# Routed experts: half of the passes on rows sorted by expert, the other half dense

## The diff under test

Passes 0 and 1 (first half of the rows, loop 1) and 6 and 7 (second half, loop 2) stay dense. Passes 2 and 3, then 4 and 5, become two rounds on sorted rows. For a round of 8 tiles VectorE and a counting product of TensorE give each of the 2 x 1024 row and expert pairs a place, every expert's share rounded up to blocks of 128 rows, 23 blocks at most. GpSimd scatters the normed rows to DRAM by 16 indirect transfers, SyncE loads them back in order, and TensorE transposes, multiplies with the expert that it has read into a register, transposes the hidden part and multiplies again, two blocks at a time. SyncE stores the results, GpSimd gathers them by 16 indirect transfers, and VectorE mixes two rows for each row. The buffers for sorted rows are filled with zeros once, in the first attention. `z` moves to a buffer of the attention, and the second layer is cut into two scopes for its semaphores.

```diff
+            for rows in g.sorted_x:
+                blocks = rows.rearrange("(p j) d -> p j d", p=P)
+                zeros = g.fill[:, 0, 0:2 * P].bitcast(F32).unsqueeze(1).to_broadcast([P, NBLK, P])
+                sp.dma_start(blocks, zeros).then_inc(g.slots_zeroed, 16)
+            sp.wait_ge(g.slots_zeroed, 16 * 2)
...
+GT = 8
+NBLK = 2 * GT + NEX - 1
+NPAIR = (NBLK + 1) // 2
+FAR = 4096.0
+YRING = 4
...
-        z = t("z", [P, NT, P])
+        z = g.xn
...
+        xb = t("xb", [P, NBLK, P])
+        xp = xs[:, 1, :, :].rearrange("p a (b c) -> p a b c", b=2)
+        hb, hbt = ht[:, 1, :, :], ht[:, 2, :, :]
+        yb = ht[:, 0, :, :].rearrange("p a (b d) -> p (a b) d", d=P)
+        back = g.xt[:, :].rearrange("p (i j d) -> p i j d", i=GT, j=2)
...
+        UNITS = ((0, (0, 1)), (1, (2, 3)), (2, (4, 5)), (3, (6,)), (4, (7,)))
+        unit_of = {n: u for u, ns in UNITS for n in ns}
+        chunks = dict(UNITS)
...
+            def count(r):
+                pe.wait_ge(picked, r + 1)
+                if r == 0:
+                    pe.wait_ge(const_set, 2)
+                else:
+                    pe.wait_ge(slots_ready, r)
+                    pe.wait_ge(experts_ready, r)
+                m, at = picks[:, :, :].rearrange("p i e -> p (i e)"), 128
+                mm(ps[:, 7, at:at + 72], lower[:, :], m, True, False)
+                for k in range(1, GT + 1):
+                    last = mm(ps[:, 7, at + NEX * k:at + 72], g.fill[:, 1, 0:P], m[:, 0:72 - NEX * k], False, k == GT)
+                last.then_inc(counted, 1)
 
...
+            def block_turn(r, i):
+                q = NPAIR * r + i
+                pe.wait_ge(loaded[i // 2], 16 * (r + 1))
+                if q >= 1:
+                    pe.wait_ge(b_high, q)
+                    pe.wait_ge(b_low, q)
+                for b in range(two(i)):
+                    last = pe.transpose(ps[:, 4, P * b:P * b + P], xb[:, 2 * i + b, :], g.ident[:, :])
+                last.then_inc(b_turned, 1)
+
+            def block_up(r, i):
+                q = NPAIR * r + i
+                pe.wait_ge(b_low, q + 1)
+                if q >= 2:
+                    pe.wait_ge(b_h, q - 1)
+                for b in range(two(i)):
+                    e = expert[2 * i + b] = pe.value_load(expert_of[0:1, r, 2 * i + b:2 * i + b + 1], min_val=0, max_val=NEX - 1)
+                    for m, (wp, part) in enumerate(PART_PRODUCTS):
+                        w = g.e_w1[:, wp, bass.ds(e, 1), :].rearrange("p e f -> p (e f)")
+                        last = mm(ps[:, q % 2, FX * b:FX * b + FX], xp[:, q % 2, part, P * b:P * b + P], w, m == 0, m == 2)
+                last.then_inc(b_up, 1)
+
+            def block_hturn(r, i):
+                q = NPAIR * r + i
+                pe.wait_ge(b_h, q + 1)
+                if q >= 2:
+                    pe.wait_ge(b_ht, q - 1)
+                for k in range(NXC * two(i)):
+                    last = pe.transpose(ps[:, 2 + q % 2, P * k:P * k + P], hb[:, q % 2, P * k:P * k + P], g.ident[:, :])
+                last.then_inc(b_hturned, 1)
+
+            def block_down(r, i):
+                q = NPAIR * r + i
+                pe.wait_ge(b_ht, q + 1)
+                if q >= 1:
+                    pe.wait_ge(b_y, q)
+                for b in range(two(i)):
+                    for f in range(NXC):
+                        w = g.e_w2[:, bass.ds(expert[2 * i + b], 1), f, :].rearrange("p e d -> p (e d)")
+                        last = mm(ps[:, 5, P * b:P * b + P], hbt[:, q % 2, FX * b + P * f:FX * b + P * f + P], w, f == 0, f == NXC - 1)
+                last.then_inc(b_down, 1)
+
+            def dense(k0, extra):
+                for k in range(k0, k0 + 2 * NEX + 2):
+                    if k < k0 + 2 * NEX:
+                        ups(k)
+                    if k >= k0 + 2:
+                        downs(k - 2)
+                    for part in extra.get(k - k0, ()):
+                        part()
+
+            def sorted_blocks(r, extra):
+                for i in range(NPAIR + 3):
+                    if i < NPAIR:
+                        block_turn(r, i)
+                    if 1 <= i <= NPAIR:
+                        block_up(r, i - 1)
+                    if 2 <= i <= NPAIR + 1:
+                        block_hturn(r, i - 2)
+                    if i >= 3:
+                        block_down(r, i - 3)
+                    for part in extra.get(i, ()):
+                        part()
+
             turn(0)
+            turn(1)
+            dense(0, {0: [lambda: route(0)], 4: [lambda: turn(2)], 5: [lambda: turn(3)], 6: [lambda: route(1)],
+                      10: [lambda: count(0)], 16: [lambda: turn(4)]})
+            pe.wait_ge(added, 4 * 2 * NEX)
+            pe.wait_ge(h_ready, 2 * NEX)
+            pe.wait_ge(experts_ready, 1)
+            sorted_blocks(0, {1: [lambda: turn(5)], 2: [lambda: route(2)], 6: [lambda: count(1)]})
+            pe.wait_ge(experts_ready, 2)
+            sorted_blocks(1, {7: [lambda: turn(6)], 8: [lambda: route(3)]})
+            pe.wait_ge(b_h, 2 * NPAIR)
+            pe.wait_ge(b_ht, 2 * NPAIR)
+            pe.wait_ge(b_y, 2 * NPAIR)
+            dense(2 * NEX, {4: [lambda: turn(7)], 5: [lambda: route(4)]})
 
...
+            def block_high(r, i):
+                q, n = NPAIR * r + i, P * two(i)
+                act.wait_ge(b_turned, q + 1)
+                if q >= 2:
+                    act.wait_ge(b_up, q - 1)
+                act.mul(xp[:, q % 2, 0, 0:n], ps[:, 4, 0:n], g.cols[:, ROW_NORMW:ROW_NORMW + 1]).then_inc(b_high, 1)
+
+            def block_silu(r, i):
+                q, n = NPAIR * r + i, FX * two(i)
+                act.wait_ge(b_up, q + 1)
+                if q >= 2:
+                    act.wait_ge(b_hturned, q - 1)
+                act.activation(hb[:, q % 2, 0:n], ps[:, q % 2, 0:n], ACT.Silu).then_inc(b_h, 1)
+
+            def block_y(r, i):
+                q, w = NPAIR * r + i, two(i)
+                act.wait_ge(b_down, q + 1)
+                if q >= YRING:
+                    act.wait_ge(y_stored[q % YRING], 16 * (q // YRING))
+                src = ps[:, 5, 0:P * w].rearrange("p (b d) -> p b d", d=P)
+                act.copy(yb[:, 2 * (q % YRING):2 * (q % YRING) + w, :], src).then_inc(b_y, 1)
+
...
+            keep_xt(1)
+            dense(0, {0: [lambda: exps(0)], 4: [lambda: keep_xt(2)], 5: [lambda: keep_xt(3)], 7: [lambda: exps(1)],
+                      11: [lambda: squares(4)], 15: [lambda: keep_xt(4)]})
+            squares(5)
+            sorted_blocks(0, {1: [lambda: keep_xt(5)], 3: [lambda: exps(2)]})
+            sorted_blocks(1, {5: [lambda: squares(6)], 7: [lambda: keep_xt(6)], 9: [lambda: exps(3)], 10: [lambda: squares(7)]})
+            dense(2 * NEX, {4: [lambda: keep_xt(7)], 6: [lambda: exps(4)]})
 
...
+            def place(u):
+                r = u - 1
+                at = 128
+                before = ps[:, 7, at:at + NEX * GT].rearrange("p (i e) -> p i e", e=NEX)
+                dve.wait_ge(counted, r + 1)
+                yield from then(dve.tensor_scalar(blocks[:, :], ps[:, 7, at + NEX * GT:at + NEX * GT + NEX], float(P - 1), None, ALU.add))
+                yield from then(dve.tensor_scalar(blocks[:, :], blocks[:, :], 7, None, ALU.arith_shift_right))
+                yield from then(dve.tensor_tensor(ahead[:, :, :], blocks[:, :].unsqueeze(1).to_broadcast([P, NEX, NEX]), earlier[:, :, :], ALU.mult))
+                yield from then(dve.tensor_reduce(begin[:, :], ahead[:, :, :], AX.X, ALU.add))
+                yield from then(dve.scalar_tensor_tensor(slot[:, :, :], begin[:, :].unsqueeze(1).to_broadcast([P, GT, NEX]), float(P), before, ALU.mult, ALU.add))
+                m = picks[:, 0:GT, :]
+                dve.scalar_tensor_tensor(near[:, :, :], m, FAR, slot[:, :, :], ALU.mult, ALU.subtract)
+                yield from then(dve.scalar_tensor_tensor(far[:, :, :], m, FAR, slot[:, :, :], ALU.mult, ALU.add))
+                dve.tensor_reduce(ends[:, 0, :], near[:, :, :], AX.X, ALU.max)
+                yield from then(dve.tensor_reduce(ends[:, 1, :], far[:, :, :], AX.X, ALU.max))
+                dve.tensor_scalar(row_at[:, r, 0, :], ends[:, 0, :], -1.0, FAR, ALU.mult, ALU.add)
+                dve.tensor_scalar(row_at[:, r, 1, :], ends[:, 1, :], 1.0, -FAR, ALU.mult, ALU.add).then_inc(slots_ready, 1)
+                yield
+
...
+            def mix(r, i):
+                ti = i + (GT if r == 0 else 0)
+                dve.wait_ge(gathered[i], 32 * (r + 1))
+                dve.wait_ge(shared, r + 1)
+                if r == 0 and i == 0:
+                    dve.wait_ge(norm.ready, 4 * NC)
+                k = 2 * GT * r + 2 * i
+                for j in range(2):
+                    if k + j:
+                        dve.wait_ge(mixed, k + j)
+                    dve.scalar_tensor_tensor(z[:, ti, :], back[:, i, j, :], share[:, r, j, i:i + 1], z[:, ti, :], ALU.mult, ALU.add).then_inc(mixed, 1)
                     yield
 
...
```

(192 more changed lines are left out.)

299 lines of the change are left out of this document (165 added, 134 removed).

## The program it belongs to

```python
def _L1_ffn_ref(z, norm_w, w_macro, w_micro, w1, w2):
    B, S, D = z.shape
    T = B * S
    for _ in range(LOOPS):                       # LOOPS = 2
        zn = _rmsnorm(z, norm_w)
        x = zn.reshape(T, D)
        combine = _combine_weights(x, w_macro, w_micro)   # [T, 8], two entries of a row are not zero
        h = jax.nn.silu(jnp.einsum('td,efd->tef', x, w1))
        y = jnp.einsum('tef,edf->ted', h, w2)
        mixed = jnp.einsum('ted,te->td', y, combine)
        z = z + mixed.reshape(B, S, D)
    return z
...
x = x + _L1_attn_a_ref(_layernorm(x, axis=-1), L1_attn_a_W)
x = x + _L1_ffn_ref(_layernorm(x, axis=-1), ...)
x = x + _L1_attn_b_ref(_layernorm(x, axis=-1), ...)
x = x + _L1_ffn_ref(_layernorm(x, axis=-1), ...)
```

## The kernel as it stood

| | |
|---|---|
| median of 3 runs | 1165.75 us (1165.35 to 1168.51) |
| profiled execution, its own time / span | 1166.28 / 1164.1 us |
| TensorE busy (PE) | 1025.7 us, 88% |
| VectorE busy (DVE) | 739.7 us, 64% |
| ScalarE busy (ACT) | 613.4 us, 53% |
| GpSimd busy (POOL) | 162.2 us, 14% |
| granted TensorE clock, mean | 0.948 of full |
| first routed stage, TensorE's steps | about 448 to 660 us of the span |
| second routed stage, TensorE's steps | about 937 to 1158 us of the span |

### One profiled run, no edit

One profiled execution on the slowest core, in us unless ns is written; L12 is line 12 of the kernel. 1 busy time (PEld: TensorE's weight loads), 2 busy tenths in 40 slices (PEclk: granted clock), 3 DMA queues, 4 the chain that ended last, 5 costly groups with the idle time before them and its releaser, 6 DMA issues. The chain is left out here.

```text
span 1164.1 us, 26632 instructions
## 1 busy us (share of the span) xinstructions
PE 1025.7 (88%) x9862; PEld 756.6 (65%) x9866; DVE 739.7 (64%) x2351; ACT 613.4 (53%) x1200; POOL 162.2 (14%) x325
## 2 busy tenths in 40 slices
PE   4697968989969567999999788999999889999996
PEld 2375845646648356999999644443344479999996
DVE  6897257867362656565555459999983365655543
ACT  2364544657744324455544265778778754555441
POOL 3232523413101000000000023110120000000000
PEclk9798988999989887999999998999999979999999
DMA  4205037110050200000000056002000000000001
GB/s 98 37 1 149 1 102 248 40 58 6 5 149 2 72 1 1 1 1 1 1 2 1 1 189 196 3 4 57 4 5 5 2 1 1 1 1 1 1 1 37
DMA packets 50403, 43.34 MB, mean 37 GB/s; under 512 B 4907, under 2 KB 47672, under 8 KB 50280
## 3 DMA queue, kind: packets, MB, share of 16 engines
q1 hardware_dynamic: 48744, 41.15, 12.0%
q0 software_dynamic: 1536, 0.50, 0.2%
HBM read 26.18 MB, written 14.02 MB: 35 GB/s over the span
## 5 line engine op out<-in xcount | busy, mean ns | idle before, releaser
L1918 DVE SCALAR_TENSOR_TENSOR r_z<-ps,r_comb,r_z 128x128 f32<-128x128 f32 x512 | 159.3, 341 | 170.3 <-issue 137.0
L1693 PEld LDWEIGHTS ps<-e_w,r_ht 128*128 128x128 f32 x2048 | 247.7, 192 | 10.8
L1693 PE MATMUL ps<-e_w,r_ht 128*128 128x128 f32 x2048 | 248.5, 275 | 0.0
L1776 ACT ACTIVATE r_ht<-ps 128x1024 f32<-128x1024 f32 x128 | 129.7, 1023 | 178.2 <-PE ps L1693 176.2
L1693 PE MATMUL ps<-r_xs,e_w 128*128 128x512 f32 x768 | 213.6, 415 | 0.0
L1480 DVE TENSOR_REDUCE cb_mx<-ps 128x2 f32<-128x256 f32 (+2 forms) x192 | 173.2, 953 | 11.7 <-PE ps L1200 10.6
L1693 PEld LDWEIGHTS ps<-r_xs,e_w 128*128 128x128 f32 x768 | 138.4, 194 | 23.7
L1467 ACT ACTIVATE cb_pt<-ps 128x512 f32<-128x512 f32 (+2 forms) x192 | 85.3, 503 | 32.6 <-PE ps L1200 31.2
L1200 PE MATMUL ps<-ks,qs 61*128 61x160 bf16 (+6 forms) x672 | 96.7, 306 | 4.5 <-DMA ks<-scratch 4.3
L1200 PE MATMUL ps<-qs,ks 64*128 64x128 bf16 (+4 forms) x840 | 93.8, 273 | 3.4 <-ACT cb_pt L1467 2.9
L1200 PE MATMUL ps<-cb_pt,va 128*32 128x256 f32 (+2 forms) x644 | 89.0, 370 | 0.0
(11 more groups left out here) (324 smaller groups left out, 1654.7 us busy)
## 6 DMA issues: line engine op xcount, KB each, us to landing
f_w<-in_L_ffn_w SPq DMA_DIRECT2D x16, 512.0 KB, 7.6
qs<-scratch SPq DMA_DIRECT2D x64, 96.0 KB, 2.4
ks<-scratch SPq DMA_DIRECT2D x64, 96.0 KB, 2.4
scratch<-ab_mixed SPq DMA_DIRECT2D x8, 384.0 KB, 3.5
scratch<-cb_mixed SPq DMA_DIRECT2D x8, 384.0 KB, 3.0
scratch<-ab_mixed SPq DMA_DIRECT2D x8, 256.0 KB, 3.6
scratch<-cb_mixed SPq DMA_DIRECT2D x8, 256.0 KB, 3.5
x<-n_L_attn_a_hidden_states SPq DMA_DIRECT2D x4, 256.0 KB, 3.9
```

Of the source, the lines that this page charges most:

```text
L1693: mm = lambda o, l, r, a=True, z=True: pe.matmul(o, l, r, start=a, stop=z)
L1776: act.activation(ht[:, k % HBUF, :, :], ps[:, 2 * (k % 2):2 * (k % 2) + 2, :], ACT.Silu).then_inc(h_ready, 1)
L1918: dve.scalar_tensor_tensor(z[:, ti, :], ps[:, 4 + k % 2, P * i:P * i + P], comb[:, n % 2, i, e // EG, e % EG:e % EG + 1], z[:, ti, :], ALU ...
```

## Timing with the edit

New time over old: 1.0116, so slower.

The changed kernel takes 1180.63 us (median of 3 runs, 1177.27 to 1182.21) against 1165.75 us: ratio 1.0116, 95% interval 1.0074 to 1.0158. It is slower by 1.2%. A second set beside fresh runs of the kernel before gave 1179.23 against 1165.63 us, ratio 1.0123 (1.0103 to 1.0143). The profiled execution took 1180.63 us, its span is 1178.9 us, 14.8 us more than before.

What follows compares the result with a forecast made beforehand. TensorE was taken to bound both routed stages: in each, 102 us of sorted work and joints replaces 107 us, two stages give back 10 us, small costs add 3: 1165.75 - 10 + 3, about 1159 us; range 1112 to 1212.

Steps and rivals of the forecast that it cites:

- mostly hidden beside dense work: GpSimd, 32 gathers and 32 scatters per stage: an estimated 1.1 us each to issue, mostly overlapped by dense passes.
- two stages give back 10 us: Both routed stages: in each, 107 us of dense passes is replaced by 102 us, together saving 10 us.
- The rounds: Sorted blocks per stage: 23 pairs at 3.2 us, 74 us, plus 8 us VectorE stalls and 6 us filling and draining.
- The joints: Two per stage, 14 us: closing the dense sums and norms, then waiting for the scatter and reload.
- The small terms: Outside the dense-for-sorted exchange: clearing rows, the extra boundary and longer starts, about 3 us.
- The range's upper part: Slower side, 0.43: register reads and indirect issues expose 28 us over 92 blocks, late scatters 20 us; about 1205 us.

Runs made afterwards that it cites:

- second profile: The changed kernel unedited, run once more beside the kernel before: 1179.23 against 1165.63 us, ratio 1.0123; its profiled execution took 1176.18 us.

## Looking back

### Why the prediction was wrong

The prediction was 1159 us, slightly faster; the kernel takes 1180.63 us, 1.2% slower than before.

- **Main cause: a wait that the sum did not have.** At the end of a routed stage GpSimd drains, and all engines wait for it. Behind the stage's 64 indirect transfers that DRAIN takes 6.60 us in place of 1.36 us, although the last of them was issued 32 us earlier; 5.2 us of it lie open in the second stage and 3.6 us in the first, 8.8 us of the kernel's time. With one DRAIN put right behind the last gathers, beside dense work, the closing ones fell back to 1.37 us and the kernel took 1169.07 us, 1.0016 (0.9999 to 1.0034) of the kernel before instead of 1.0123 (1.0103 to 1.0143). With gathers added to the kernel before, the closing DRAIN took 1.455 us behind one and 3.986 us behind 32, so it goes by their number. The forecast counted the transfers as "mostly hidden beside dense work", which is true of most of their issue and not of what they leave behind. The Trainium skill, page "VectorE: DVE Perf Modes", section "The DRAIN you can't avoid", tells of DRAINs of about 12 ns on all five engines that come from the runtime's preamble and postamble. The closing DRAIN of a stage is the kernel's own and another thing: at the ends of this trace's scopes those of four engines last 7 to 19 ns, and GpSimd's at the end of a routed stage 6600 ns.
- **The step "two stages give back 10 us" failed too.** With the DRAIN's cost gone the kernel is as fast as before, not 7 us faster. TensorE's stretch from the first product to the last was to shrink by 5 us in each stage; it went from 217.3 to 218.9 us in the first and stayed at 217.3 us in the second, and in a second profile, with shorter starts, it was 216.5 and 214.2 us. The exchange itself came out as forecast: 107 us of dense passes for 102 us of sorted rounds and joints, measured in the second stage as 42.8 + 43.3 = 86.1 us of rounds and 6.8 + 8.5 + 0.5 = 15.8 us of joints, 101.9 us. What the sum did not have is that the four dense passes that are left became dearer: 115.4 us for 4 x 26.76 = 107 us. Of that, 3.2 us are a slow start that the kernel before has too (217.3 us for 8 x 26.76 = 214.1 us), 3.7 us a long start, and 1.4 us a wait for a norm.
- **The rounds came out right by two misses that cancel.** The forecast had 74 + 8 = 82 us for 23 pairs of blocks with VectorE's stalls, and 6 us for filling and draining. Between the first and the last transposes of the hidden part, eleven pairs apart, the two rounds take 32.7 and 33.6 us. That is 3.0 us a pair with the stalls in it, or 69 us for 23 pairs, and leaves 17 us of 86.1 for filling and draining. A part of it is TensorE's clock, which stood at half rate (0.50) for the first 6 us of each round, behind gaps of 6.8 and 8.5 us in which TensorE had no work: an estimated 2.5 us a round. The four dense passes are 128 pairs of a tile and an expert, 0.84 us each; the sorted rounds are 46 blocks, 1.87 us each, as a block adds three transposes and a register read to its products. The read was put at a part of 0.6 us for two blocks. With experts fixed in the program (every block computed, but not with its own expert) the rounds got 7.7 us shorter for 23 pairs, 0.33 us a pair, and the kernel took 1164.99 us; with the early DRAIN as well it took 1153.04 us, 0.9902 (0.9879 to 0.9926) of the kernel before.
- **The joints were right in size and half right in reason.** They were to be the closing of the dense sums and norms, then the wait for scatter and reload. At the first, the two run side by side and end nearly together: with the reload made to wait for no scatter, the gap shrank by 1.9 us only. At the second the wait is the scatter's and the reload's: it fell from 8.5 to 4.0 us. An indirect transfer was estimated at 1.1 us of GpSimd and took 0.97 us and a gap of 0.30 us, so sixteen take 20 us. The Trainium skill, page "DMA: Bandwidth & Descriptors", section "SWDGE vs HWDGE vs iDMA", says that for transfers issued from GpSimd, direct and indirect, software on its cores computes the descriptors; the trace fits that, with GpSimd occupied 0.95 to 0.97 us by each indirect one.
- **The small terms were too small.** Clearing rows, the extra scope and longer starts had 3 us. The clearing cost nothing that shows: the first routed stage began 1.3 us earlier than before. The extra scope's end cost 1.0 us (with the early DRAIN, VectorE waits 1.3 us at it, for 0.3 us before the change). The starts cost 2.1 to 2.2 us each, as two chunks are transposed and routed ahead of the first sums, 4.3 us in all.
- **The whole account of the first profile**, 14.8 us between the spans: 8.8 us of DRAIN, 4.3 us of starts, 1.0 us of scope, 1.6 us more in the first stage's TensorE stretch, 0 in the second's, and -1.1 us outside the two stages; 0.2 us is left over. TensorE's clock stays at half rate for longer in some starts, both of this profile among them; in a second profile with shorter ones the two routed stages were 5.6 us shorter together. This was seen, not explained.

The range's upper part named dearer register reads and transfers as the way to a slower kernel (1159 + 28 + 20 us is 1207 us, not 1205 us as it has). The reads cost less than their estimate, the transfers 1.27 us apart for 1.1 us, and the kernel came out slower by another way.

### What to carry to other kernels

Indirect transfers of GpSimd leave a debt of about 0.08 us each (128 rows) that the next DRAIN of GpSimd pays, so a stage that ends in a barrier wants a DRAIN of its own behind the last transfer, where GpSimd is idle. When dense work is exchanged for sorted work, count what the joints, the block's own transposes and the read of its expert take: here 128 dense pieces in 107 us became 46 sorted ones in 102 us. Where busy time falls (by 62 us on the busiest engine) and the time rises, look at the starts and ends of the stages.

### What the runs showed of the hardware

- GpSimd's DRAIN behind 1, 32 and 64 indirect transfers of 128 rows: 1.455, 3.986 and 6.60 us where it is 1.362 us behind none (1.26 us of it GpSimd's last addition), each time some 32 us or more after the last of them was issued.
- Behind 24 plain software transfers GpSimd's DRAIN took 2.03 us.
- An indirect transfer of 128 rows of 512 bytes holds GpSimd 0.97 us as a scatter and 0.95 us as a gather, with 0.30 us between two; the last scatter landed 2.24 us after it started.
- TensorE stood 0.2 to 0.6 us in front of most products whose expert is read into a register.
- The same program's half-rate stretch at the start of a stage lasted about 3 us behind its second norm transposes in some executions and 12 us in others.
- Behind gaps of 6.8 and 8.5 us without work the granted clock was 0.50 for TensorE's next 6 us or so.
